# Transposes moved from TensorE to the DMA in both attentions, and expert results added to the output itself

## What was changed

All 16-bit transposes of the two attentions are done by DMAs that SyncE issues, straight into SBUF, but for those of the probabilities of the last 8 head pairs. `z` is doubled, the probabilities get a second buffer of turned halves (in a part of `hT` that has been read), and the order of the turned halves in it changes. The residual stream is saved to the output, the scatters add to it, and the scatter's bound makes the DMA skip rows beyond it; the final copy goes. The three operations that find each slot's expert move behind those that find the rows to gather.

```diff
 # first attention, SyncE
+                def turn(i):
+                    sp_.wait_ge(z_done, i + 1)
+                    need(sp_, k_done, i - 1)
+                    need(sp_, v_done, i - 1)
+                    sp_.dma_start(zT[i % 2][:, :, :], z[i % 2][:, :], transpose=True).then_inc(zT_in[i % 2], 16)
+                def turn_out(j):
...
+                    sp_.dma_start(zoT[:, :, :, :].rearrange("p a k n -> p (a k) n"), zo[:, :, :].rearrange("p a c -> p (a c)"), transpose=True).then_inc(zoT_in, 16)
+                def turn_hidden(j):
+                    sp_.wait_ge(hl_done, j + 1)
+                    for a in range(2):
+                        at = (j % 2 * 2 + a) * P
+                        sp_.dma_start(hT[:, j // 2, :, at:at + P], hp[:, a, :, :].rearrange("p l c -> p (l c)"), transpose=True).then_inc(hT_in, 16)
...
+                for t in steps:
+                    if tile(t + 4):
+                        turn(t + 4)
+                    if t % 2 == 0 and 2 <= (t + 6) // 2 < NSPLIT:
+                        split_load((t + 6) // 2)
+                    if pair(t, 3) is not None and t < NT - 1:
+                        turn_out(pair(t, 3))
+                    if pair(t, 7) is not None:
+                        turn_hidden(pair(t, 7))
 # first attention, ScalarE
-                    nc.scalar.copy(zT[i % 2][:, :, :].rearrange("p j n -> p (j n)"), g0[:, :].bitcast(BF16)[:, 0:QKV * C]).then_inc(zT_done, 1)
 # first attention, TensorE
-                    for n in range(QKV * NCH):
-                        nc.tensor.transpose(g0[:, :].bitcast(BF16)[:, n * P:(n + 1) * P], z[:, n * P:(n + 1) * P], ident16[:, :])
 # second attention, SyncE
+                def turn_p(n):
+                    sp.wait_ge(pl_done, n + 1)
+                    if reader_before(n) >= 0:
+                        sp.wait_ge(o_done, 2 * reader_before(n) + 2)
+                    if second(n):
+                        sp.wait_ge(q_done, 2 * H2)
+                    sp.dma_start(pT_of(n)[:, :, :, :, :].rearrange("p l e a n -> p (l e a) n"), p_hl[n % 2][:, :, :].rearrange("p l n -> p (l n)"), transpose=True).then_inc(turned_in[n % 2], 16)
...
                 for N in steps:
+                    if pair(N) and N < TAIL:
+                        turn_p(N)
 # second attention, TensorE
                 def attend(h):
-                    pe.wait_ge(pT_done, h // 2 + 1)
+                    if h < 2 * TAIL:
+                        pe.wait_ge(turned_in[h // 2 % 2], turned_count(h // 2))
+                    else:
+                        pe.wait_ge(pT_done, h // 2 - TAIL + 1)
...
-                    if pair(N):
-                        turn_p(N)
 # experts
-                for c in range(0, NCHUNK, 2):
-                    part = slice(c * NT * P // NCHUNK, (c + 1) * NT * P // NCHUNK)
-                    sp.dma_start(out.rearrange("b s c -> (b s) c")[part, :], dram["token_out"][part, :]).then_inc(s["out_saved"], 16)
-                sp.wait_ge(s["out_saved"], 16 * NCHUNK)
...
-                    nc.gpsimd.indirect_dma_start(out=dram["token_out"], out_offset=bass.IndirectOffsetOnAxis(ap=to[n % 2][:, 0:1], axis=0),
-                                                 in_=y[n % 2][:, :], in_offset=None, compute_op=ALU.add).then_inc(y_saved[n % 2], 16)
+                    nc.gpsimd.indirect_dma_start(out=dram["out_rows"], out_offset=bass.IndirectOffsetOnAxis(ap=to[n % 2][:, 0:1], axis=0),
+                                                 in_=y[n % 2][:, :], in_offset=None, bounds_check=NT * P - 1, oob_is_err=False, compute_op=ALU.add).then_inc(y_saved[n % 2], 16)
...
                 nc.vector.tensor_scalar(from_all[:, :], from_f[:, :], 0.0, None, ALU.max).then_inc(s["named"], 1)
+                c.link(nc.vector.tensor_tensor(passed[:, :, :], ends[a][0:1, :].unsqueeze(1).to_broadcast([1, NSLOT, NE]),
+                                               cst[0:1, SIDX:SIDX + NSLOT].unsqueeze(2).to_broadcast([1, NSLOT, NE]), ALU.is_le))
+                c.link(nc.vector.tensor_reduce(slot_f[:, :], passed[:, :, :], AX.X, ALU.add))
+                nc.vector.tensor_scalar(slot_e[:, :], slot_f[:, :], NE - 1.0, None, ALU.min).then_inc(s["slot_ready"], 1)
```

More of the change, by code:

```diff
@@ L125, in attention @@
         u = sb("u", [P, QKV, C], F32)
-        z = sb("z", [P, QKV * C], BF16)
+        z = [sb(f"z{i}", [P, QKV * C], BF16) for i in range(2)]
         zT = [sb(f"zT{i}", [P, QKV * NCH, P], BF16) for i in range(2)]
@@ L154, in attention @@
         wabs_ready, wsum_ready, w_rounded, w_ready = (sem("a_" + n) for n in ("wabs_ready", "wsum_ready", "w_rounded", "w_ready"))
+        zT_in, zoT_in, hT_in = [sem(f"a_zT_in{i}") for i in range(2)], sem("a_zoT_in"), sem("a_hT_in")
         u_done, sc_done, yq_done, z_done, kd_done, t_done, zT_done = (sem("a_" + n) for n in ("u_done", "sc_done", "yq_done", "z_done", "kd_done", "t_done", "zT_done"))
@@ L158, in attention @@
             sem("a_" + n) for n in ("rows_done", "s_done", "mx_done", "sub_done", "exp_done", "p_done", "pT_done", "o_done", "rden_done", "ao_done"))
[L159 to L162, removed]
+        ug_done, sq_done, rms_done, so_done, yo_done, zo_done, wo_done = (
+            sem("a_" + n) for n in ("ug_done", "sq_done", "rms_done", "so_done", "yo_done", "zo_done", "wo_done"))
+        x_done, st_done, rs_done, h_done, hh_done, hl_done = (
+            sem("a_" + n) for n in ("x_done", "st_done", "rs_done", "h_done", "hh_done", "hl_done"))
         high_done, up_done, low_done, vo_done, vo_high, vo_low = (sem("a_" + n) for n in ("high_done", "up_done", "low_done", "vo_done", "vo_high", "vo_low"))
@@ L195, in _, with split_load @@
                         sp_.dma_start(cst[:, :], dram["consts"]).then_inc(in_c, 16)
-                for n in range(NSPLIT):
+                def split_load(n):
                     need(sp_, low_done, n - 1)
                     sp_.dma_start(raw[n % 2][:, :], splits[n][0]).then_inc(raw_in[n % 2], 16)
-                    if n == 1:
-                        sp_.dma_start(wvT_raw[:, :, :], dram["wvT"].rearrange("d (h c) -> d h c", c=CC)).then_inc(in_vo, 16)
-                        sp_.dma_start(wo2_raw[:, :, :], dram["wo2"].rearrange("(h d) o -> d h o", d=D2)).then_inc(in_vo, 16)
+                def turn(i):
[4 more added lines that the diff above has]
+                def turn_out(j):
+                    sp_.wait_ge(zo_done, j + 1)
+                    need(sp_, wo_done, j)
+                    sp_.dma_start(zoT[:, :, :, :].rearrange("p a k n -> p (a k) n"), zo[:, :, :].rearrange("p a c -> p (a c)"), transpose=True).then_inc(zoT_in, 16)
[4 more added lines that the diff above has]
+                        sp_.dma_start(hT[:, j // 2, :, at:at + P], hp[:, a, :, :].rearrange("p l c -> p (l c)"), transpose=True).then_inc(hT_in, 16)
+                split_load(0)
+                split_load(1)
+                sp_.dma_start(wvT_raw[:, :, :], dram["wvT"].rearrange("d (h c) -> d h c", c=CC)).then_inc(in_vo, 16)
+                sp_.dma_start(wo2_raw[:, :, :], dram["wo2"].rearrange("(h d) o -> d h o", d=D2)).then_inc(in_vo, 16)
+                for t in steps:
[7 more added lines that the diff above has]
+                        turn_hidden(pair(t, 7))
+                sp_.wait_ge(hT_in, 32 * 5)
             @block.gpsimd
@@ L220, in h_low, with split_low @@
                     nc.gpsimd.tensor_tensor(hp[:, :, 1, :], h[:, :, :], hp[:, :, 0, :], ALU.subtract).then_inc(hl_done, 1)
-                def split_low(n):
+                def split_low(n, behind):
                     pool.wait_ge(up_done, n + 1)
+                    if tile(behind):
+                        pool.wait_ge(sc_done, 2 * behind + 2)
                     parts = splits[n][4]
@@ L265, in quantise, with key_scales @@
                         nc.scalar.activation(u[:, j, :], u[:, j, :], ACT.Identity, scale=qsc[:, i, j:j + 1], bias=magic).then_inc(yq_done, 1)
-                def turned(i):
+                def key_scales(i):
                     act.wait_ge(t_done, i + 1)
-                    need(act, k_done, i - 1)
-                    need(act, v_done, i - 1)
-                    nc.scalar.copy(zT[i % 2][:, :, :].rearrange("p j n -> p (j n)"), g0[:, :].bitcast(BF16)[:, 0:QKV * C]).then_inc(zT_done, 1)
                     need(act, kf_done, i - 1)
-                    nc.scalar.copy(dk[i % 2][:, :], g0[:, 3 * P:4 * P]).then_inc(zT_done, 1)
+                    nc.scalar.copy(dk[i % 2][:, :], g0[:, 0:P]).then_inc(zT_done, 1)
                 def query(i):
@@ L568, in values, with key_scales @@
                     last.then_inc(v_done, 1)
-                def turn(t, i):
-                    pe.wait_ge(z_done, i + 1)
+                def key_scales(i):
                     pe.wait_ge(kd_done, i + 1)
-                    need(pe, zT_done, 2 * i)
-                    need(pe, zoT_done, passed(t, 4))
-                    for n in range(QKV * NCH):
```

(112 more changed lines are left out.)

90 lines of the change are left out of this document (27 added, 63 removed).

## The computation

```python
# x: (32, 64, 256), ctx: (32, 64, 128)
x = x + attn(layernorm(x))            # 16 heads of 16; quantised ("bitlinear") wq, wk, wv, wo
x = x + xattn(layernorm(x), ctx)      # 16 heads of 128; keys and values from ctx
x = x + ffn(layernorm(x))             # 8 experts of 688, the best 2 of each token
# bitlinear: rmsnorm, round to 8 bits, times rounded weights
# xattn: q, k rms-normed by head; softmax(q k^T / sqrt(128)) v; then Wo
# ffn: combine = softmax over the top 2 router logits; sum of combine * (silu(g) * u) @ down
```

## Baseline

| | |
|---|---|
| time, median of 3 (lowest, highest) | 887.26 us (885.89, 889.66) |
| the profiled execution: its time, its span | 884.71 us, 882.9 us |
| mean granted TensorE clock | 0.951 |
| busy over the span: TensorE, VectorE, ScalarE, GpSimd | 751.9, 608.0, 491.6, 381.2 us |

### Its profile

One profiled execution on the slowest core, in us unless ns is written; L12 is line 12 of the kernel. 1 busy time (PEld: TensorE's weight loads), 2 busy tenths in 40 slices (PEclk: granted clock), 3 DMA queues, 4 the chain that ended last, 5 costly groups with the idle time before them and its releaser, 6 DMA issues. The chain is left out here.

```text
span 882.9 us, 27620 instructions
## 1 busy us (share of the span) xinstructions
PE 751.9 (85%) x11193; PEld 539.9 (61%) x11193; DVE 608.0 (69%) x1069; ACT 491.6 (56%) x923; POOL 381.2 (43%) x446
## 2 busy tenths in 40 slices
PE   0498888987987999999999996987399999999991
PEld 0387777876443666666656665766257777777771
DVE  5788898864899899999899897967843333333330
ACT  0687777764776776767776774544023333333330
POOL 0123222222355555545554556620045556666642
PEclk9999988896999999999999998999599999999997
DMA  9200000000464434344434442619849889988875
GB/s 324 73 27 26 29 27 25 27 27 15 130 196 142 145 105 152 100 133 130 156 104 137 128 141 89 227 40 413 324 102 144 144 144 144 144 141 146 142 119 131
DMA packets 141402, 112.37 MB, mean 127 GB/s; under 512 B 88768, under 2 KB 121664, under 8 KB 141088
## 3 DMA queue, kind: packets, MB, share of 16 engines
q1 hardware_dynamic: 127792, 91.99, 37.9%
q0 software_dynamic: 7488, 10.23, 7.8%
q10 hardware_dynamic: 6000, 8.39, 2.7%
HBM read 63.13 MB, written 29.10 MB: 104 GB/s over the span
## 5 line engine op out<-in xcount | busy, mean ns | idle before, releaser
L1779 DVE SCALAR_TENSOR_TENSOR f_slot_work<-psu,f_slot_work 128x688 f32<-128x688 f32 x39 | 34.1, 874 | 116.2 <-PE psu L1850 116.2
L1331 PE MATMUL xbank_a<-arena,x_o 128*128 128x256 f16 x768 | 96.8, 277 | 8.6 <-DVE x_o L1136 6.1
L1591 POOL DMA_INDIRECT token_out<-f_y,f_to x39 | 62.2, 1595 | 78.2 <-ACT f_y L1649 58.8
L1331 PEld LDWEIGHTS xbank_a<-arena,x_o 128*128 128x128 f16 x768 | 72.2, 99 | 28.3 <-DVE x_o L1136 16.1
L1867 PE MATMUL fbank<-arena,f_slot_work 128*128 (+1 forms) x663 | 82.7, 273 | 2.5 <-DMA f_slot_work<-hid_hl 2.5
L1236 PE MATMUL xbank_qk<-arena 128*128 128x512 f16 x336 | 83.5, 385 | 1.3 <-DVE q_hl L1126 1.3
L875 POOL TENSOR_TENSOR x_pf<-x_sc,x_rden 128x512 f32<-128x512 f32 x32 | 33.4, 1042 | 103.9 <-DVE x_rden L1159 103.9
L1867 PEld LDWEIGHTS fbank<-arena,f_slot_work 128*128 128x128 f16 (+1 forms) x663 | 64.5, 98 | 20.8 <-issue 10.9
L1850 PE MATMUL psg<-wgu,f_slot_work 128*128 x468 | 75.0, 310 | 2.1 <-DMA f_slot_work<-rows_in 2.1
L1850 PE MATMUL psu<-wgu,f_slot_work 128*128 x468 | 74.6, 309 | 0.0
L1641 ACT CAST hid_hl<-f_slot_work 128x688 f16<-128x688 f32 x39 | 29.8, 765 | 77.3 <-DVE f_slot_work L1779 77.3
(11 more groups left out here) (297 smaller groups left out, 1879.3 us busy)
## 6 DMA issues: line engine op xcount, KB each, us to landing
arena<-in_wx SPq DMA_DIRECT2D x51, 256.0 KB, 3.9
wgu<-w_hl SPq DMA_DIRECT2D x2, 5504.0 KB, 25.9
ao<-key_norms SPq DMA_DIRECT2D x64, 128.0 KB, 3.8
w_hl<-cT SPq DMA_DIRECT2D x26, 256.0 KB, 2.1
w_hl<-x_pair SPq DMA_DIRECT2D x25, 256.0 KB, 3.3
ao<-in_wx SPq DMA_DIRECT2D x10, 256.0 KB, 3.8
w_hl<-ao SPq DMA_DIRECT2D x10, 256.0 KB, 2.7
x_sb<-in_x SPq DMA_DIRECT2D x4, 512.0 KB, 9.3
```

The lines of the kernel that those rows point to most:

```text
L1331: last = nc.tensor.matmul(acc[t // 2][:, (t % 2) * C:(t % 2 + 1) * C], o_hl[h % 2][:, a, at:at + P], wvo[:, b, e, :], start=(e == 0 and j ...
L1591: nc.gpsimd.indirect_dma_start(out=dram["token_out"], out_offset=bass.IndirectOffsetOnAxis(ap=to[n % 2][:, 0:1], axis=0), in_=y[n % 2][:, ...
L1779: nc.vector.scalar_tensor_tensor(out=h3, in0=psu[:, :].rearrange("p (c n) -> p c n", c=2)[:, :, 0:FH], scalar=HID_UP / (H_UP * W_UP), in1= ...
```

## Forecast, written ahead of the run

The prediction had TensorE and VectorE share the bound in both attentions and TensorE alone bound the expert loop. Its terms, 9 + 6 + 1.2 + 7.2 = 23.4 us, gave about 864 us, between 844 and 880.

## Measured

Faster: a run takes 2.7% less time than it did.

The changed kernel took 864.01 us (862.21 to 866.69, 4 runs) beside 887.99 us for the kernel before: a ratio of 0.9734, 95% interval 0.9707 to 0.9761, 24.0 us less. The profiled execution took 866.69 us, the longest of the four, and that of before 884.71 us, shorter than any timed one, so the two traces show 18.0 us of the 24.

The account below looks back on a forecast made before the run.

Parts of the forecast that it names:

- 9 us in the first attention: First attention: moving z's transposes to DMA frees 10.2 us of TensorE work and 14.1 of waiting; 9 us counted as gained.
- 6 in the second: Second attention: moving 24 pairs' probability transposes off TensorE saves 18 us at most; 6 us counted, VectorE leaving little room.
- 1.2 in the routing: Routing: two operations of 0.48 us and a small third leave the chain ahead of the first gather, about 1.2 us.
- 7.2 at the end: End: the copy from the scratch tensor to the output goes, and with it the 7.2 us the end waits on it.
- VectorE's 10.1 us of work per 11.1 us pair leaves less than 1 us a pair: Second attention, each head pair: VectorE is nearly full, so freeing TensorE can gain less than 1 us a pair.
- The way to the slower side: Transposes queue on SyncE behind weight pieces and land late, losing 1.2 us per pair over 24 pairs: 908 us; slower, chance 0.10.
- 14.1 us of waiting for z: First attention: TensorE's waiting for z, counted beside 10.2 us of transposes as time the DMA transposes would relieve.

## Looking back

### Why the total was right and some of its terms were not

The forecast was 864 us from four terms: 9 us in the first attention, 6 in the second, 1.2 in the routing, 7.2 at the end. The measured time is 864.01 us. That it met the forecast so closely is luck: in the traces the four stages gained 6.9, 6.4, -0.4 and 5.2 us, 18.1 together, and the second attention's gain hangs on two new waits in GpSimd's program, of which the forecast says nothing: without them the kernel took 877.9 us.

**The main cause.** Of the 24 us, 13.9 come back when two new waits in GpSimd's program are taken out, 11.8 of them in the second attention by the traces. Two parts of the change shorten the steady part of the second attention, most of it only together: TensorE no longer turns the probabilities, and GpSimd waits with its two-input subtraction on a weight piece until VectorE has done its own two-input work. Before, VectorE's subtraction of the row maxima often started inside GpSimd's; it took 1365 ns on average, and 0.69 us where it ran alone. One pair of heads took 10.86 us before and 10.27 after; with the transposes moved but the waits taken out 10.87, with the waits alone 10.57. In times: the change without the two waits took 877.9 us (0.9889 of the kernel before), the waits alone in the kernel before 884.4 (0.9947), the full change 864.0 (0.9734). The changed kernel without the waits, in which GpSimd's two operations on a piece were replaced by a fill, took 861.6 us with 9.97 us a pair; so it is the collision that costs, not the order in which the pieces come. GpSimd also had less to do there, which may be why this pair is the shortest. Beside the second attention, the first gained 6.9 us in the trace and the end 5.2.

**Second attention: 6 us forecast, 6.4 in the trace of the change, and 9.3 and 9.8 in two kernels that differ from it only at the end or in the routing.** The step that failed is "VectorE's 10.1 us of work per 11.1 us pair leaves less than 1 us a pair". It took VectorE's busy time for work. Of the 43.7 us that the subtraction of the row maxima was busy, 16.1 were gone after. The sign was in the trace of before: a mean of 1365 ns beside 686 ns for a reduction over the same 128x512, and a timeline of both engines shows the overlap. The Trainium skill, "SBUF — State Buffer", section "SBUF: two separate sides", says that VectorE with two SBUF inputs and a GpSimd instruction that reads SBUF exclude each other for a whole instruction, whichever starts first. The traces agree: 1.58 us instead of 0.69 where GpSimd was first, and GpSimd's 1.52 instead of 1.16 where VectorE was.

**The way to the slower side**, transposes that queue on SyncE among weight pieces and land late, did not come true. The turned probabilities landed 3.9 us (median) after their issue, and TensorE waited 7.6 us for them over 24 pairs, about what it had waited for ScalarE's copies (6.3 us over 32). Only the start of the second attention got slower: from its first projection to its first product with the output weights took 69.3 us before and 75.2 after, with one wait of 6.2 us of ScalarE for a piece's load. With the transposes without the waits it was 73.8, with the waits without the transposes 73.1, so either part slows it; how is not shown.

**First attention: 9 us forecast, 6.9 in the trace.** The size was near, but its reading was wrong: "14.1 us of waiting for z" is one wait at the start of the pipeline, not a sum over tiles, and a single wait of 12.5 us for GpSimd's scaled identity has its place now. What there was to win was TensorE's 10.2 us on z, its 2.4 and 2.5 us on the transposes of the attention's outputs and of the hidden rows, and ScalarE's copies. How much of it arrives varies: counted from the start of the span to the second attention's first projection, five kernels with the transposes moved took 209.8 to 216.7 us, two without 218.7 and 218.9. Two of the five, both without the waits, have the same first attention, and the mean granted clock from 30 us to its end was 0.90 where it ended at 210.9 us and 0.86 where it ended at 216.7. The clock does not order them: with the slots' experts moved ahead again the stage ended at 210.1 us at 0.85. What makes the difference is not shown. GpSimd's other new wait, in this stage, shortens two small VectorE operations from 679 and 583 ns to 229 and 194 on average, and does not move the stage: with this wait and without the transposes it took 218.7 us, without either 218.9.

**Routing: 1.2 us gain forecast, none measured.** The three operations did leave the chain ahead of the gather, but TensorE waits for their result ahead of 28 idle matmuls, 8.35 us together, whose results nothing reads. They now wait 2.4 us for it, and became the end of the chain. From the experts' statistics to the first gate matmul took 54.0 us before, 54.4 after, and 53.9 in the changed kernel with the old order (a single run). The forecast looked only at what the operations delayed, not at who waits for them.

**End: 7.2 us forecast, 5.2 in the trace.** From the last scaling to the end took 15.6 us before, 10.4 after, and 15.8 with the copy put back. The copy's wait of 7.2 us went, and SyncE's wait at the end of the block grew from 0.2 to 5.3. The step that missed is that the whole wait for the copy was taken as gained, with no look at what ran beside it. That was GpSimd's drain, the instruction with which it leaves the block. In the records of every trace here it begins with the last scatter's issue and takes 8.2 us. Before, it ran from 870.03 to 878.27 us beside the copy, which landed at 882.48; after, it ran from 856.40 to 864.63, and only the closing barrier came behind it. So the copy had stuck out by 4.2 us. The drain also began 1.9 us behind the last scaling instead of 2.7. What it does in these 8.2 us is not shown, and no run was without it.

### What to carry to other kernels

Compare the mean of one operation with others of the same shape before calling an engine the bound: a VectorE operation at twice its kin's time, with both inputs in SBUF, may stand behind GpSimd. A wait in GpSimd's program can be worth more than moving work between engines: the second attention took 378.4 us with the transposes moved and 366.6 with the waits added, where moving the transposes with the waits in place took it from 370.2 to 366.6. When two engines are both near the bound of a loop, a change to one may show nothing until the other is freed, so try the parts of a change alone and together. Before an operation is moved back, look for every engine that waits for its result. Before a wait at the end is counted as gained, look for what else ends shortly before it.

### What the runs showed that was not expected

- The parts do not add: in the steady second attention the transposes alone were worth 0.0 us a pair, the waits alone 0.3, both 0.6 to 0.7.
- In the first attention a VectorE operation on 128x3 elements, 0.23 us elsewhere, took 1.71 us when it started 0.43 us into a two-input operation of GpSimd of 2.12 us: the hold-up follows the length of GpSimd's instruction, not the size of VectorE's.
- GpSimd's drain at the end of the last block took 8.2 us in all seven traces, whatever came before it, and is the end of the changed kernel.
- A DMA transpose of 128x1024 16-bit elements inside SBUF landed 3.0 to 5.4 us after its issue, at a mean DMA share of 0.64 from 330 to 520 us, and TensorE waited only 5.0 us in all for these from 330 to 520 us.
